# Scores on 32x64 parts and aggregation on 64x32 parts of TensorE

## What was changed

SI becomes one step for a duo: 64 matmuls in place of 2 x 8, each with 32 rows (one head) of queries of 64 tokens against that head's 64 landmark keys, taken directly from LMS. The four groups of 32 rows write to the four banks of SBANK; the two tiles lie side by side in every bank. KL, its copies by ScalarE and its clearing go away, and LMS keeps a place of its own. AT becomes one step: 16 matmuls in place of 2 x 4, each with 64 rows and 32 columns of M, written to both ring banks, with a one-column "settle" matmul ahead of them. M no longer holds zeros. The next duo's Q now waits for the subtraction (SH) of both tiles, and both tiles' SH wait for the one SI. The tables of all four engines were made anew, in both phases.

```diff
 PE_STEPS = steps("""
...
-YT7 TR0.0.1 TR0.1.0 TR0.1.1 MFIN SI1.0 AT0.0 AT0.1 SI1.1 PJ0.0 PJ0.1 Q2.0 TR1.0.0 TR1.0.1 Q2.1 TR1.1.0 TR1.1.1 TU0.0
-TU0.1 SI2.0 AT1.0 AT1.1 FF0.0 SI2.1 FF0.1 PJ1.0 PJ1.1 Q3.0 Q3.1 TR2.0.0 TR2.0.1 TR2.1.0 TR2.1.1 TU1.0 SI3.0 TU1.1
...
+TR0.1.1 PINV24 YT7 SI1 MFIN AT0 PJ0.0 PJ0.1 TR1.0.0 TR1.0.1 Q2.0 Q2.1 TU0.0 TR1.1.0 TR1.1.1 TU0.1 SI2 AT1 FF0.0 FF0.1
+PJ1.0 PJ1.1 Q3.0 Q3.1 TR2.0.0 TR2.0.1 TR2.1.0 TR2.1.1 SI3 TU1.0 TU1.1 FF1.0 FF1.1 AT2 Q4.0 PJ2.0 PJ2.1 TR3.0.0
...
-RING = [s for s in PE_STEPS if s[0] in ("K", "V", "ET", "YT", "AT", "TU") or s[0] == "TR" and s[2] == 0
-        or s[0] == "PINV" and PINV[s[1]] == "A"]
+RING = []
+for s in PE_STEPS:
+    if s[0] == "AT":
+        RING += [(*s, 0), (*s, 1)]
+    elif s[0] in ("K", "V", "ET", "YT", "TU") or s[0] == "TR" and s[2] == 0 or s[0] == "PINV" and PINV[s[1]] == "A":
+        RING.append(s)
...
-        KL = sb("KL", [P, G, 256])
-        M = sb("M", [P, PAIRS, 2 * DH])
+        LMS = sb("LMS", [P, 2 * G, LM])
+        M = sb("M", [P, 4, 2, DH])
...
-        def m_block(h):
-            r = slice(64 * h, 64 * h + 64)
-            return M[r, :, 32 * h:32 * h + DH], PIB[r, 0:PAIRS * DH].rearrange("p (a d) -> p a d", d=DH)
+        def m_block(h, r):
+
+            return (M[64 * r:64 * r + 64].rearrange("p (a q) c d -> p q c a d", q=2)[:, h],
+                    PIB[64 * h:64 * h + 64, 0:PAIRS * DH].rearrange("p (c q a d) -> p q c a d", q=2, a=2, d=DH)[:, r])
...
-        def settle_pe():
-            nc.tensor.matmul(PIB[0:32, 0:1], SETTLE[:], SETTLE[:, 0:1], start=True, stop=True)
+        def settle_pe(w):
+            nc.tensor.matmul(w[0:32, 0:1], SETTLE[:], SETTLE[:, 0:1], start=True, stop=True)
...
                         elif half == 0:
-                            pe.wait_ge(b_sub, b * TILES + d * 2 - 1)
+                            pe.wait_ge(b_sub, b * TILES + d * 2)
...
                     elif kind == "SI":
-                        _, d, s = st
-                        if s == 0:
-                            pe.wait_ge(q_act, b * DUOS + d + 1)
-                            pe.wait_ge(q_dve, b * DUOS + d + 1)
-                            if d == 0:
-                                pe.wait_ge(kl_done, b * 4 + 4)
-                        elif d == 0:
+                        d = st[1]
+                        pe.wait_ge(q_dve, b * DUOS + d + 1)
+                        if d == 0:
                             pe.wait_ge(s_exp, (b + 1) * (PAIRS * CH))
                         else:
                             pe.wait_ge(c_act, b * TILES + d * 2)
                             pe.wait_ge(c_dve, b * TILES + d * 2)
+                        pe.wait_ge(q_act, b * DUOS + d + 1)
                         for g in range(G):
-                            for q in range(2):
-                                r, at = slice(64 * q, 64 * q + 64), s * 1024 + (q * G + g) * P
-                                mm = nc.tensor.matmul(SBANK[:, at:at + P], Q[r, g, s * P:(s + 1) * P],
-                                                      KL[r, g, q * P:(q + 1) * P], start=True, stop=True)
+                            for c in range(4):
+                                rows, at = slice(64 * (c % 2), 64 * (c % 2) + 64), 256 * (c // 2) + g * LM
+                                for i in range(4):
+                                    r = slice(32 * i, 32 * i + 32)
+                                    mm = nc.tensor.matmul(SBANK[rows, i * 512 + at:i * 512 + at + LM],
+                                                          Q[r, g, c * 64:(c + 1) * 64], LMS[r, G + g, :],
+                                                          start=True, stop=True)
                         mm.then_inc(b_ready, 1)
...
                     elif kind == "AT":
-                        _, d, half = st
-                        w = bank_free(b, st, last)
-                        if half == 0:
-                            if d == 0:
-                                pe.wait_ge(m_act, b + 1)
-                                pe.wait_ge(m_dve, b + 1)
-                            pe.wait_ge(c_act, b * TILES + d * 2 + 2)
-                            pe.wait_ge(c_dve, b * TILES + d * 2 + 2)
-                        for k in range(2):
-                            g = 2 * half + k
-                            for q in range(2):
-                                p = 2 * g + q
-                                mm = nc.tensor.matmul(w[64 * q:64 * q + 64, k * 256:(k + 1) * 256], M[:, p, :],
-                                                      AT[:, q * G + g, :], start=True, stop=True)
+                        d = st[1]
+                        banks = [WORK[WORK_BANK[(*st, r)]] for r in range(2)]
+                        users = [WORK_LAST[(*st, r)] for r in range(2)]
+                        for r in range(2):
+
+                            if users[r][:2] != ("TR", d) and (r or users[0][0] != users[1][0]):
+                                bank_free(b, (*st, r), last)
+                        if d == 0:
+                            pe.wait_ge(m_act, b + 1)
+                            pe.wait_ge(m_dve, b + 1)
+                        pe.wait_ge(c_act, b * TILES + d * 2 + 2)
+                        pe.wait_ge(c_dve, b * TILES + d * 2 + 2)
+                        settle_pe(banks[0])
+                        for c in range(2):
+                            for i in range(4):
+                                for r, w in enumerate(banks):
+                                    rows = slice(64 * r, 64 * r + 64)
+                                    mm = nc.tensor.matmul(w[32 * i:32 * i + 32, c * 256:(c + 1) * 256], M[rows, i, c, :],
+                                                          AT[rows, 2 * i + c, :], start=True, stop=True)
                         mm.then_inc(d_ready, 1)
...
-                    elif kind == "KL":
-                        for i in range(4):
-                            r = slice(32 * i, 32 * i + 32)
-                            nc.scalar.copy(KL[r, :, i * LM:(i + 1) * LM], LMS[r, G:2 * G, :]).then_inc(kl_done, 1)
...
-                        nc.scalar.copy(OH[:, 2 * half:2 * half + 2, :], w[:].rearrange("p (k m) -> p k m", k=2)
+                        nc.scalar.copy(OH[:, half::2, :], w[:].rearrange("p (k m) -> p k m", k=2)
                                        ).then_inc(d_hi, 1)
                     elif kind == "XN":
...
-                        sims = SBANK[:, s * 1024:(s + 1) * 1024].rearrange("p (h m) -> p h m", m=LM)
-                        dve.wait_ge(b_ready, b * TILES + d * 2 + s + 1)
-                        link(nc.vector.tensor_reduce(MX[:, s, :], sims, X, ALU.max))
+                        sims = SBANK[:].rearrange("p (i s g m) -> p i s g m", i=4, s=2, m=LM)[:, :, s]
+                        most = MX[:, s, :].rearrange("p (i g) -> p i g", i=4)
+                        dve.wait_ge(b_ready, b * DUOS + d + 1)
+                        link(nc.vector.tensor_reduce(most, sims, X, ALU.max))
                         if d:
                             dve.wait_ge(c_ready, (b * DUOS + d - 1) * 4 + 2 * s + 2)
                         else:
                             dve.wait_ge(av_ready, b * (PAIRS * CH) + (PAIRS - 1) * CH + 1)
-                        nc.vector.tensor_tensor(PR[:, s, :].rearrange("p (h m) -> p h m", m=LM), sims,
-                                                spread(MX[:, s, :], P, HEADS, LM), sub).then_inc(b_sub, 1)
+                        nc.vector.tensor_tensor(PR[:, s, :].rearrange("p (i g m) -> p i g m", i=4, m=LM), sims,
+                                                MX[:, s, :].rearrange("p (i g o) -> p i g o", i=4, o=1).to_broadcast(
+                                                    [P, 4, G, LM]), sub).then_inc(b_sub, 1)
...
```

More of the change, by code:

```diff
@@ L64 @@
 PE_STEPS = steps("""
[L65 to L69, removed]
@@ L70 @@
-PINV13 ET4.3 AV4.1 AV4.2 YT3 PINV14 S6.0 S6.1 AV4.3 ET5.0 ET5.1 PINV15 S6.2 AV5.0 ET5.2 ET5.3 AV5.1 PINV16 YT4 S6.3
-AV5.2 AV5.3 PINV17 S7.0 ET6.0 S7.1 PINV18 S7.2 ET6.1 S7.3 PINV19 AV6.0 ET6.2 ET6.3 PINV20 AV6.1 AV6.2 YT5 Q0.0 AV6.3
-ET7.0 ET7.1 Q0.1 ET7.2 AV7.0 PINV21 SI0.0 AV7.1 ET7.3 PINV22 SI0.1 Q1.0 AV7.2 AV7.3 YT6 PINV23 Q1.1 TR0.0.0 PINV24
-YT7 TR0.0.1 TR0.1.0 TR0.1.1 MFIN SI1.0 AT0.0 AT0.1 SI1.1 PJ0.0 PJ0.1 Q2.0 TR1.0.0 TR1.0.1 Q2.1 TR1.1.0 TR1.1.1 TU0.0
-TU0.1 SI2.0 AT1.0 AT1.1 FF0.0 SI2.1 FF0.1 PJ1.0 PJ1.1 Q3.0 Q3.1 TR2.0.0 TR2.0.1 TR2.1.0 TR2.1.1 TU1.0 SI3.0 TU1.1
@@ L75 @@
[L75 to L79, removed]
+V0.0 V0.1 LM V0.2 LMT V0.3 SIM V0.4 V0.5 S0.0 S0.1 S0.2 S0.3 PINV0 V0.6 PINV1 S1.0 ET0.0 S1.1 K1.0 K1.1 S1.2 PINV2
@@ new lines @@
+S1.3 AV0.0 ET0.1 V0.7 ET0.2 AV0.1 PINV3 S2.0 S2.1 ET0.3 K1.2 K1.3 AV0.2 ET1.0 AV0.3 PINV4 S2.2 S2.3 ET1.1 PINV5 ET1.2
+AV1.0 AV1.1 PINV6 ET1.3 ET2.0 AV1.2 PINV7 S3.0 AV1.3 YT0 S3.1 ET2.1 S3.2 S3.3 K2.0 K2.1 PINV8 K2.2 K2.3 AV2.0 PINV9
+AV2.1 ET2.2 S4.0 ET2.3 PINV10 S4.1 YT1 AV2.2 AV2.3 ET3.0 ET3.1 S4.2 PINV11 AV3.0 YT2 S4.3 ET3.2 AV3.1 ET3.3 PINV12
```

(69 more changed lines are left out.)

15 lines of the change are left out of this document (9 added, 6 removed).

## The program it belongs to

```python
q_l = q.reshape(b, h, m, l, dh).mean(axis=3)      # landmarks, m = 64
k_l = k.reshape(b, h, m, l, dh).mean(axis=3)
attn1 = softmax(q @ k_l.T)                        # 2048 x 64 for each head
attn2 = softmax(q_l @ k_l.T)                      # 64 x 64
attn3 = softmax(q_l @ k.T)                        # 64 x 2048
out = attn1 @ (pinv(attn2) @ (attn3 @ v))         # pinv: 6 iterations
x = layernorm(x + out @ Wout + bout)
x = layernorm(x + quantised(x) @ quantised(rhs))
```

## Baseline

| | |
|---|---|
| time, median of 3 runs | 2886.28 us (2884.66 to 2887.98) |
| profiled execution: time, span | 2885.72 us, 2883.8 us |
| TensorE matmul busy | 2766.8 us (96% of the span), 25872 records |
| TensorE weight load busy | 2362.1 us (82%) |
| VectorE busy | 2067.5 us (72%) |
| ScalarE busy | 1545.6 us (54%) |
| GpSimd busy | 1161.1 us (40%) |
| mean granted TensorE clock | 0.984 of full |

### One profiled run, no edit

The page is one execution under the profiler, slowest core; times in us unless marked ns, Lnnn a source line. Parts: engine busy times, 40 slices in busy tenths (PEclk is TensorE's granted clock), DMA queues, the critical chain, the costliest instruction groups (busy, mean ns, idle before and its releaser), DMA issues.

```text
span 2883.8 us, 68093 instructions
## 1 busy us (share of the span) xinstructions
PE 2766.8 (96%) x25872; PEld 2362.1 (82%) x25872; DVE 2067.5 (72%) x3857; ACT 1545.6 (54%) x2677; POOL 1161.1 (40%) x1626
## 2 busy tenths in 40 slices
...
DMA packets 84397, 155.69 MB, mean 54 GB/s; under 512 B 8256, under 2 KB 41024, under 8 KB 79680
## 3 DMA queue, kind: packets, MB, share of 16 engines
...
## 4 chain that ended last, share of the span: by engine, by line
PE 60%; POOL 23%; issue 10%; DVE 4%; ACT 2%; POOLq 1%; DMA 0%; DVEq 0%; ACTq 0%
PE WORK L513 8%; PE WORK L514 8%; PE WORK L515 8%; PE EB L662 7%; PE EB L637 5%; POOL PR L480 4%; PE WORK L626 4%; POOL ZB L488 4%; POOL XR L476 3%; POOL RSTD L461 3%; POOL ZB L489 3%; PE SBANK L617 2%; PE SBANK L618 2%; PE SBANK L513 2%; PE WORK L662 2%
## 5 line engine op out<-in xcount | busy, mean ns | idle before, releaser
L480 POOL TENSOR_TENSOR PR<-PR,SM 128x1024 f32<-128x1024 f32 x128 | 243.4, 1905 | 1437.5 <-DVE SM L1118 1436.4
L513 PE MATMUL SBANK<-XH,WQH 128*128 128x256 f32 x1024 | 294.4, 287 | 0.0
L513 PE MATMUL WORK<-WSH,XH 128*128 128x256 f32 x1024 | 292.4, 286 | 0.1
L515 PE MATMUL SBANK<-XH,WQL 128*128 128x256 f32 x1024 | 289.6, 283 | 0.0
L515 PE MATMUL WORK<-WSH,XL 128*128 128x256 f32 x1024 | 289.6, 283 | 0.0
L514 PE MATMUL WORK<-WSL,XH 128*128 128x256 f32 x1024 | 289.5, 283 | 0.0
L514 PE MATMUL SBANK<-XL,WQH 128*128 128x256 f32 x1024 | 289.4, 283 | 0.0
L875 ACT CAST ETB<-WORK 128x512 fp32r<-128x512 f32 x256 | 148.7, 588 | 243.5 <-PE WORK L626 171.2
L797 ACT ACTIVATE KT<-WORK,BIAS 64x512 fp32r<-64x512 f32 x256 | 174.9, 683 | 183.0 <-PE WORK L515 179.6
L990 DVE SCALAR_TENSOR_TENSOR KT<-WORK,BIAS,KT 64x512 fp32r<-64x512 f32 x256 | 192.0, 750 | 106.4 <-ACT KT L797 102.7
L1076 DVE TENSOR_TENSOR ETB<-WORK,ETB 128x512 fp32r<-128x512 f32 x256 | 174.4, 689 | 107.8 <-ACT ETB L875 106.2
...
## 6 DMA issues: line engine op xcount, KB each, us to landing
...
XR<-_attn_hidden_states_dram SPq DMA_DIRECT2D x128, 256.0 KB, 2.7
out_dram<-ZB SPq DMA_DIRECT2D x128, 256.0 KB, 2.1
...
```

The source lines that it names most:

```text
L480: nc.gpsimd.tensor_tensor(pr, pr, SM[:, s, :].rearrange("p (h a) -> p h a", a=1).to_broadcast([P, HEADS, LM]), ALU.mult).then_inc(b_norm, 1)
L513: nc.tensor.matmul(out_ap, lh, rh, start=start, stop=False)
L515: return nc.tensor.matmul(out_ap, ll, rh, start=False, stop=stop)
```

## Forecast, written ahead of the run

It took TensorE to bound the kernel where the change acts. About 1.3 us saved a duo, times 64 duos, gave 83 us (58 to 122), of which about half, 40 us, was kept: 2846 us, between 2795 and 2898.

## On the chip

New time over old: 1.0537, so slower.

The changed kernel takes 3040.64 us (3038.57 to 3043.76) against 2885.78 us for the kernel before: 1.0537 times as long, 95% interval 1.0518 to 1.0555, or 155 us more. The profiled execution took 3038.57 us, its span is 3036.2 us.

A forecast was written before the change was run, and what follows sets the result against it.

The forecast's parts named there:

- What bounds the kernel: Where the change acts: TensorE is the bound, busy 165.52 of 172 us in one second phase.
- What the new parts take: TensorE, each duo: AT saves 0.8 us, SI 0.1 to 1.1; likely 1.3 together, 83 us for 64 duos.
- What of it comes off the end: Kernel time: about half of TensorE's 83 us, 40 us; VectorE nearly as tight and joint waits limit it.
- The strongest way to the other side: SI's short records paced by issue, SI 3.8 us; 0.8 us or more lost a duo, some 2940; slower 0.21.

## Looking back

### Why the prediction was wrong

It said 2846 us, faster with a chance of 0.72; the kernel takes 3041.

The main cause is the joined score step. One SI for both tiles over all four banks puts waits into nearly every duo on the engine that bounds the kernel. With the matmuls of before left as they were and only this join made, in the old order, the kernel took 3020.0 us against 2886.8: 133 us more, at the same busy time of TensorE as its trace counts it and 132 us more idle, of which an estimated 14 at most are records that the trace lacks. The new AT, joined as well, was no gain and no loss alone (+4 us). In the changed kernel TensorE waits 42.0 us at SI for the copies out of the upper banks (not a wait before), 57.1 us for OL, the low part of AT's result (8.0 before), 32.5 us for QT at the quantised product (0.7 before), and stands 38.8 us in gaps inside or before SI and AT that no semaphore explains; how much of this is SI's join under the new tables was not measured by itself.

The Trainium skill says in "TensorEngine Tiling (Array Packing)", section "Restrictions and Gotchas", that different row tiles write to different PSUM banks and can't use one bank at the same time; the change's four groups of 32 rows lie in four banks in this way, and no run here put two of SI's in one. The landmark product does put its four groups of rows two to a bank; no run here shows whether those two run at one time.

**What bounds the kernel.** The prediction said TensorE, by 165.52 us of 172 in a second phase. That held: every loss here is TensorE's idle time or its clock.

**What the new parts take.** AT was to go from 1.88 to about 1.1 us and SI from 2.18 to somewhere between 1.1 and 2.1. Measured by starts in a duo at full clock they take 1.13 and 1.51 us: together 1.42 us less, which for 64 duos would be 91 us. The prediction had 1.3 us and 83, which is near. But not all duos run at full clock, and TensorE's busy time fell by only 32.6 us in all.

**What of it comes off the end.** This is the step that failed. The prediction named the right waits, that SI "has to wait until all four banks are free, and both tiles' softmax starts later together", and then sized them by a flat discount: "I keep about half, 40 us". It priced them at 43 us, and the join alone costs 133. The first of them could have been sized from the trace of before. The transposes fill the upper banks, and two copies, 0.59 us on ScalarE and 0.69 us on VectorE, must read them; in the changed kernel TensorE waits for them in six duos of each batch, 0.9 us on average (42.0 us in 48 waits). With only that wait added to the old kernel it took 2941.1 us, 54 more, with 46.5 us of waits of TensorE at SI. Then, the softmax of the first tile used to begin after its own SI, 1.09 us long, and Q could follow when its two banks had been read; now Q waits for the second tile's subtraction as well, 37.2 us in the run with the join alone, but only 5.8 us in the changed kernel; with the changed kernel's forms in the old order it is 30.6, so the new tables take most of it away. The rest of that run's loss is in smaller waits, the largest at the projection and the YB transposes. Before, the second half of SI was work that TensorE could do while others read the first. The prediction also named no wait for the joined AT: alone, the new AT made TensorE wait for OL for 43.2 us in place of 8.0, which used up the 33.4 us that it saved in busy time. The prediction's other reason for its discount, that VectorE becomes nearly as tight, did not come true: in a second phase VectorE is busy for 148.6 of 194 us.

**The tables.** The prediction gave them no term. With the old forms the new tables cost 47 us (2933.5 us), and the wait for QT at the quantised product comes with them (30.3 us there, 0.7 before). With both steps joined and SI in old parts they help by 49: 3063 us with the old order, 3014 with the new. They suit the joins, but can't hide them.

**The strongest way to the other side.** It was to be the issue of short records, with SI at 3.8 us. SI's own pace was no trouble: 11.8 ns a record (1.51 us for 128), less than the 15 ns that had been read. But there is a cost beside it: gaps with no semaphore behind them, which the prediction didn't have. With SI's 16 old matmuls put back in the changed kernel, the 39 us of such gaps at SI and AT went to nothing and the kernel took 3013.8 us in place of 3040.6. So even the faster matmuls were a loss of 27 us where they stand.

**The clock.** The prediction had no term for it either. The mean granted clock fell from 0.984 to 0.962. The share of full speed that was lost went from 46 us (0.016 x 2883.8) to 115 (0.038 x 3036.2), so at most 69 us come this way, less where TensorE was idle in them. PJ is where it shows: its three groups are busy for 655.7 us in place of 615.3, with the same matmuls. The clock seems to follow from the waits, and not to be a cause of its own: in one duo of the changed kernel it stood near half its level (0.56) for PJ right after TensorE had been idle for 1.91 us, and was at full level 4 us later. No run changes the clock by itself.

The sum, by runs, each against the one before: the new tables with the old forms +47 us (2886 to 2933), both joins and AT's parts on top +80 (to 3014), SI's short parts on top +27 (to 3041). That is 155. In this order the join of SI can't be taken apart from that of AT; alone, in the old order, SI's join is +133, the new scores as a whole +112, and the new AT +4.

Open stays why the two joins together, in the old order, cost 39 us more than the sum of each alone. What is seen of it is TensorE's wait for OL: 84.7 us in that run, for 22.7 with SI's join alone, 43.2 with the new AT alone and 8.0 before.
